# The last 512 columns of the second layer as two blocks of 256, in two banks

## The chip, the cores and the metric

The kernel runs on all 8 cores of one Trainium2 chip, each with 4 of the 32 samples and nothing exchanged between cores. The metric is the device time of the slowest core, in microseconds (us). The names in the profile: PE is TensorE (matmuls), PEld its loading of stationary operands, DVE is VectorE, ACT is ScalarE, POOL is GpSimd, SP is SyncE, which here only issues DMAs. L933 is line 933 of the kernel.

## The reference, cut to what matters

```python
x = x + ffn0(conv0(x))               # grouped 9-tap conv, then gate/up/down layers with low-rank parts
y = att_mixed(x)                     # per sample a 64x64 matrix (agg_w) mixed by a softmax, and a bias agg_b:
                                     #   out = einsum('boi,bih->boh', agg_w, x) + agg_b
logits = y.reshape(T, H) @ router_weight.T + router_bias      # T rows of H = 1024, 64 experts
scores = softmax(logits); topk_w, topk_idx = top_k(scores, 8)
w_dense = zeros.at[rows, topk_idx].add(topk_w)
out = x + y * sum(topk_w) + w_dense @ expert_bias
```

A core holds 4 samples of 64 channels, that is 256 rows of 1024 columns. Everything is float32. The second layer of `ffn0` ("down", 2752 to 1024) is the part that the change cuts differently.

## The kernel before, in words

**Tiling.** The 256 rows are two pairs p = 0, 1 of 128 rows (two samples each). The 1024 columns are blocks d = 0, 1 of 512, one PSUM bank each (a bank holds 128 x 512 float32). `PARTS` lists the parts n in which the work behind the second layer is done: 0 = (pair 0, columns 0 to 511), 1 = (0, 512 to 1023), 2 = (1, 0 to 511), 3 = (1, 512 to 767), 4 = (1, 768 to 1023). So parts 3 and 4 are already 256 columns wide for the work behind the sum, while the sum itself is made for both at once.

**Stages.** First the convolution and its turning; then the first layer (`layer`, L815 to L821) in units of 128 hidden rows, each weight split into a high and a low part in fp32r, matmuls 256 columns wide; then the second layer. A sum of the second layer (`second`, L867 to L869) has five slots s of three matmuls (high by high, high by low, low by high) and two ending matmuls (`second_ends`, L875 and L877), 17 in all, each 512 wide.

**Behind the sum of a part**, always in this order:

1. `residual(n)` on DVE (L557): x1 = sum + x, into SBUF; raises `x1_ok`.
2. `mix_turned(n)` on PE (L890): x1 times the mixed matrix `agg`, which also turns it, one operation of 128 columns per tile (two records each in the profile); then `turned(n)` on ACT (L427) copies it to `flT`.
3. `scores` on PE (L912), one operation per tile of 128 into the router's bank (two records each). For parts 0 and 1 it goes by expert (L921), is copied by ACT (L490) and turned back into rows (L906, L929).
4. When all scores of a pair are there (`lg_ps`), routing: `logits_max` (L563), `exps` on ACT (L437, L441), `route` on DVE (L569 to L582), of which the operation at L578 writes `kept` (raises `kept_ok`).
5. `turn_weights(p)` on PE (L933) turns `kept`, ACT copies it (L445) to `wT`, and `bias_mix(n)` on PE (L943, L944) multiplies it with the expert biases, split in two.
6. Beside this `turn_back` on PE (L900), `flat` on ACT (L432) and `scale` on DVE (L588) make x1 + y * sum(topk_w); `finish(n)` (L596) adds the biases and SP stores the part (L309).

**What sets the order.** Each engine has one instruction list in the order in which it is written, and counts semaphores; nothing is planned at run time. PE's list around the change (L1027 to L1051): `second` of part 2, `mix_turned(0)` and `(1)`, slot 0 of the last sum, scores of parts 0 and 1, `turn_back(0, d)`, `mix_turned(2)`, `scores_by_row(0)` (it raises `lg_ps` for pair 0), slots 1 to 4 of the last sum, `turn_weights(0)`, `score_bias(1)`, one tile of scores of part 2, the two ends of the last sum, `bias_mix(0)`, `bias_mix(1)`, `mix_turned(3)`, `mix_turned(4)`, the other seven tiles of scores, `turn_back(1, d)`, six small matmuls that keep PE busy (L739), `turn_weights(1)`, `bias_mix(2)` to `(4)`. DVE's list: `residual` 0 to 2, `logits_max(0)`, `route(0)`, `scale(0, d)`, `residual(3)`, `residual(4)`, `finish(0)`, `finish(1)`, `logits_max(1)`, `route(1)`, `scale(1, d)`, `finish(2)` to `(4)`.

The function that computes a part's columns and the banks:

```python
PARTS[-1:] = [(PAIRS - 1, slice(a, a + BANK // 2)) for a in (L - BANK, L - BANK // 2)]
def ffn_bank(p, d):
    return (4, 5, 0, 1)[2 * p + d]
```

Of the kernel before, what the change touches and what calls it, by code (L numbers as in the profile page):

```python
# [16 lines left out]
P = 128  # L17
BANK = 512
# [7 lines left out]
F = L // FOLD  # L26
# [3 lines left out]
ND = L // BANK  # L30
# [44 lines left out]
def build(nc, packA, packB, packC, pick_d, xq_d, ash_d, w_d, b_d, a2_d, w2_d, eb_d, out):  # L75
    with ExitStack() as ctx:
# [152 lines left out]
        def columns(p):  # L229
            return slice(p * P, (p + 1) * P)  # L230

        def ffn_bank(p, d):
            return (4, 5, 0, 1)[2 * p + d]

        def mix_bank(n):
            return (0, 4, 1, 6, 2)[n]

        def flT_bank(n):
            return (6, 7, 6, 7, 3)[n]

        def flat_bank(p, d):
            return (2, 3, 2, 7)[2 * p + d]

        def router_bank(p):
            return 4 + p
# [5 lines left out]
        def wait_w2(eng, s):  # L251

            eng.wait_ge(w2L_ok, s + 1)
# [9 lines left out]
        def part(n):  # L263

            p, cols = PARTS[n]
            at = cols.start % BANK
            return p, cols, range(cols.start // P, cols.stop // P), slice(at, at + cols.stop - cols.start)


        @block.sync  # L270
# [80 lines left out]
        def _(act):  # L351
# [70 lines left out]
                act.activation(hsH[:, s], hf[:, s], ACT.Copy).then_inc(hsH_ok, 1)  # L422

            def turned(n):
                p, cols, tiles, _ = part(n)
                act.wait_ge(flT_ps, n + 1)
                act.activation(flT[:, p, tiles.start:tiles.stop].rearrange("p t n -> p (t n)"), ps[:, flT_bank(n), 0:len(tiles) * P],  # L427
                               ACT.Copy).then_inc(flT_ok, 1)
# [76 lines left out]
        def _(dve):  # L505
# [46 lines left out]
                dve.tensor_tensor(hsL[:, s], hf[:, s], hsH[:, s].bitcast(F32), ALU.subtract).then_inc(hsL_ok, 1)  # L552

            def residual(n):
                p, cols, _, own = part(n)
                dve.wait_ge(ffn_ps, 2 * p + cols.start // BANK + 1)
                dve.tensor_tensor(x1[:, p, cols].rearrange("p (q n) -> p q n", n=F),  # L557
                                  ps[:, ffn_bank(p, cols.start // BANK), own].rearrange("p (q n) -> p q n", n=F),
                                  xq[:, p, cols.start // F:cols.stop // F, PAD:PAD + F], ALU.add).then_inc(x1_ok, 1)

            def logits_max(p):
# [22 lines left out]
            def scale(p, d):  # L584
                cols = slice(d * BANK, (d + 1) * BANK)
                dve.wait_ge(wsum_ok, p + 1)
                dve.wait_ge(flat_ok, 2 * p + d + 1)
                dve.scalar_tensor_tensor(fl[:, p, cols], fl[:, p, cols], sm[:, p, 4:5], x1[:, p, cols], ALU.mult, ALU.add)\  # L588
                    .then_inc(scaled, 1)

            def finish(n):
                p, cols, _, _ = part(n)
                d = cols.start // BANK
                dve.wait_ge(scaled, 2 * p + d + 1)
                dve.wait_ge(mix_ps, n + 1)
                dve.scalar_tensor_tensor(fl[:, p, cols], ps[:, mix_bank(n), 0:cols.stop - cols.start], sm[:, p, 2:3], fl[:, p, cols], ALU.mult,  # L596
                                         ALU.add).then_inc(fin_ok, 1)
# [119 lines left out]
            residual(2)  # L717
            logits_max(0)
            route(0)
            scale(0, 0)  # L720
            scale(0, 1)
            residual(3)
            residual(4)
            finish(0)
            finish(1)
# [9 lines left out]
        def _(pe):  # L735
# [120 lines left out]
                                    stop=(at >= UNITS - NQD), skip_group_check=True)  # L856
                return ins

            def second(p, d, slots):
                to = ps[:, ffn_bank(p, d), :]  # L860
                cols = slice(d * BANK, (d + 1) * BANK)
                for s in slots:
                    if p == 0 and d == 0:
                        pe.wait_ge(hsL_ok, s + 1)
                        wait_w2(pe, s)
                    hi, lo = hsH[:, s, columns(p)], hsL[:, s, columns(p)]
                    pe.matmul(to, hi, w2H[:, s, cols], start=(s == 0), stop=False)  # L867
                    pe.matmul(to, hi, w2L[:, s, cols], start=False, stop=False)  # L868
                    pe.matmul(to, lo, w2H[:, s, cols], start=False, stop=False)  # L869

            def second_ends(p, d, part):
                to = ps[:, ffn_bank(p, d), :]
                cols = slice(d * BANK, (d + 1) * BANK)
                if part == 0:
                    pe.matmul(to, remA[:, columns(p)], w2H[:, FULL, cols], start=False, stop=False)  # L875
                else:
                    pe.matmul(to, remB[:, columns(p)], w2L[:, FULL + 1, cols], start=False, stop=True).then_inc(ffn_ps, 1)  # L877

            def mix_turned(n):

                p, _, tiles, _ = part(n)
# [12 lines left out]
            def turn_back(p, d):  # L894

                pe.wait_ge(flT_ok, (1, 2, 3, 5)[2 * p + d])
                if (p, d) == (1, 0):
                    pe.wait_ge(flat_ok, 1)
                for t in range(LT // ND):
                    ins = pe.transpose(ps[:, flat_bank(p, d), t * P:(t + 1) * P], flT[:, p, d * LT // ND + t, :], B("ident"))  # L900
                ins.then_inc(flat_ps, 1)
# [4 lines left out]
                pe.matmul(ps[:, router_bank(p), EXP:2 * EXP], B("ident"), score0[:, p], start=True, stop=False)  # L906

            def scores(n, own=slice(None)):
                p, _, tiles, _ = part(n)
                pe.wait_ge(flT_ok, n + 1)  # L910
                for t in tiles[own]:
                    ins = pe.matmul(ps[:, router_bank(p), EXP:2 * EXP], flT[:, p, t, :], rwT[:, t, :], start=False, stop=(t == LT - 1))  # L912
                if t == LT - 1:
                    ins.then_inc(lg_ps, 1)

            def scores_by_expert(n):

                p, _, tiles, _ = part(n)
# [14 lines left out]
                pe.transpose(ps[:, router_bank(p), P:2 * P], kept[:, p].bitcast(F32).rearrange("p a e -> p (a e)"), B("ident")).then_inc(wT_ps, 1)  # L933

            def bias_mix(n):
                p, cols, _, _ = part(n)
                pe.wait_ge(wT_ok, p + 1)
                if n == 0:
                    pe.wait_ge(eb_ok, 1)
                if n != 1:  # L940
                    pe.wait_ge(*((x1_ok, 3), None, (x1_ok, 5), (flT_ok, 3), (flat_ok, 3))[n])
                to = ps[:, mix_bank(n), 0:cols.stop - cols.start]
                pe.matmul(to, wT[:, p], ebH[:, cols], start=True, stop=False)  # L943
                pe.matmul(to, wT[:, p], ebL[:, cols], start=False, stop=True).then_inc(mix_ps, 1)  # L944
# [56 lines left out]
            pe.wait_ge(h_ok, UNITS - 2)  # L1001
            z2_units(range(UNITS - 2))
            for s in range(FULL - 1):
                for d in range(ND):
                    second(0, d, range(s, s + 1))
# [4 lines left out]
            for d in range(ND):  # L1010
                second(0, d, range(FULL - 1, FULL))
            pe.wait_ge(rem_ok, 2)
            wait_w2(pe, FULL)
            for d in range(ND):
                second_ends(0, d, 0)
            pe.wait_ge(z2s_ok, 1)
            pe.matmul(ps[LOW:LOW + QD, 7, 0:TOK], C("sel"), z2s[:], start=True, stop=True).then_inc(z2sum_ps, 1)
            second(1, 0, range(2))
            pe.wait_ge(z2_ok, 1)
            for d in range(ND):  # L1020
                second_ends(0, d, 1)
            second(1, 0, range(2, FULL))
            for half in range(2):
                second_ends(1, 0, half)
            for n in range(2):
                mix_turned(n)
            second(1, 1, range(1))  # L1027
            for n in range(2):
                scores_by_expert(n)
            for d in range(ND):  # L1030
                turn_back(0, d)
            mix_turned(2)
            scores_by_row(0)
            second(1, 1, range(1, FULL))
            turn_weights(0)
            score_bias(1)
            scores(2, slice(0, 1))
            for half in range(2):
                second_ends(1, 1, half)
            bias_mix(0)  # L1040
            bias_mix(1)
            mix_turned(3)
            mix_turned(4)
            scores(2, slice(1, None))
            scores(3)
            scores(4)
            for d in range(ND):
# [126 lines left out]
```

## Time and profile before

| | us |
|---|---|
| median of 3 runs | 98.68 (98.57 to 98.97) |
| the profiled execution's own time | 99.08 |
| its span on the slowest core (core 5) | 97.3 |
| spans of the eight cores | 95.8 to 97.3 |
| PE busy / PEld busy | 90.3 (93%) / 76.4 (79%) |
| DVE / ACT / POOL busy | 62.6 / 47.6 / 11.7 |

The span runs from the first to the last instruction of a core; the execution's own time has 1.78 us more around it. Busy times are averages over stages with different limits, so the stretch from 76 us to the end, in which the changed code runs, has to be read by itself. A matmul's duration in the profile reaches beyond the start of the next, as matmuls are pipelined: what a matmul costs in a row of them is the distance between two starts.

### The profile page before, as it was taken

The numbers are of one execution on the slowest core, as the hardware profiler recorded it, in microseconds if no ns is written. First come the engines' busy times: TensorE is split into PE (matmuls) and PEld (weight loads), VectorE is DVE, ScalarE is ACT, GpSimd is POOL, SyncE is SP. The second block draws the span as 40 slices with busy tenths as digits, with TensorE's granted clock in tenths as the row PEclk, the third lists the DMA queues.
The fourth block names the chain that finished last, engine by engine and source line by source line (L and its number), as shares of the span: only waits on it lengthen the run. The fifth ranks groups of instructions, "written<-read, shape, count | busy, mean of one in ns | idle before, by whom it ended". The sixth has DMA issues, their size and how long they took to land.

```text
span 97.3 us, 1906 instructions; the slowest of 8 cores (95.8 to 97.3 us)
## 1 busy us (share of the span) xinstructions
PE 90.3 (93%) x752; PEld 76.4 (79%) x752; DVE 62.6 (64%) x130; ACT 47.6 (49%) x92; POOL 11.7 (12%) x23
## 2 busy tenths in 40 slices
PE   5999999998699999999999999999999999999540
PEld 5999776587698889889988987677657779789430
DVE  0164312649998988698968788969444900774790
ACT  5012445498588755967787367900000046413800
POOL 7100000030000000000000000009988000000000
PEclk9999999999999999999999999999999999999996
DMA  2989999999999999991000000000000000003205
GB/s 30 303 170 256 250 274 229 401 364 303 310 293 357 325 333 320 325 327 54 0 7 0 0 0 0 0 0 7 0 0 0 0 0 0 0 0 113 109 3 213
DMA packets 5296, 13.80 MB, mean 142 GB/s; under 512 B 756, under 2 KB 1656, under 8 KB 5288
## 3 DMA queue, kind: packets, MB, share of 16 engines
q1 hardware_dynamic: 5144, 13.42, 44.4%
q10 hardware_dynamic: 144, 0.26, 0.8%
q8 instruction: 6, 0.10, 0.4%
q14 instruction: 2, 0.02, 0.1%
HBM read 12.64 MB, written 1.05 MB: 141 GB/s over the span
## 4 chain that ended last, share of the span: by engine, by line
issue 44%; PE 15%; DMA 13%; SPq 11%; POOL 9%; DVE 3%; ACT 1%; DVEq 1%; POOLq 0%
DMA pc<-packC 13%; PE ps L890 4%; SPq L273 3%; POOL mixed L332 3%; SPq L280 3%; SPq L291 2%; POOL mixed L334 2%; POOL mixed L336 2%; PE ps L912 2%; PE ps L867 1%; PE ps L943 1%; POOL agg L339 1%; PE ps L869 1%; PE ps L868 1%; SPq L285 1%
## 5 line engine op out<-in xcount | busy, mean ns | idle before, releaser
L815 PE MATMUL ps<-xsH,wL 128*128 128x256 f32 x88 | 24.1, 296 | 0.0
L816 PE MATMUL ps<-xsH,wH 128*128 128x256 f32 x88 | 22.7, 280 | 0.0
L815 PEld LDWEIGHTS ps<-xsH,wL 128*128 128x128 f32 x88 | 16.5, 187 | 1.4
L821 PE MATMUL ps<-xsL,wH 128*128 128x256 f32 x88 | 17.5, 279 | 0.0
L816 PEld LDWEIGHTS ps<-xsH,wH 128*128 128x128 f32 x88 | 16.6, 188 | 0.0
L821 PEld LDWEIGHTS ps<-xsL,wH 128*128 128x128 f32 x88 | 13.5, 187 | 0.0
L402 ACT ACTIVATE hr<-ps 128x256 f32<-128x256 f32 x22 | 8.2, 382 | 9.6 <-PE ps L821 8.3
L524 DVE TENSOR_TENSOR wL<-wraw,wH 128x1024 fp32r<-128x1024 f32 x9 | 11.0, 1223 | 2.3 <-ACT wH L389 2.3
L427 ACT ACTIVATE flT<-ps 128x512 f32<-128x512 f32 (+1 forms) x5 | 2.5, 509 | 16.8 <-PE ps L890 16.7
L389 ACT ACTIVATE wH<-wraw 128x1024 fp32r<-128x1024 f32 x10 | 10.5, 1052 | 0.1
L739 PE MATMUL ps<-warm 128*128 128x128 bf16 x110 | 9.6, 265 | 1.0 <-POOL warm L315 1.0
L540 DVE TENSOR_TENSOR hr<-hr,ps 128x256 f32<-128x256 f32 x22 | 8.8, 418 | 2.5 <-PE ps L821 2.5
L739 PEld LDWEIGHTS ps<-warm 128*128 128x128 bf16 x110 | 9.2, 122 | 1.0 <-POOL warm L315 1.0
L867 PE MATMUL ps<-w2H,hsH 128*128 128x512 f32 x20 | 8.5, 424 | 0.0
L332 POOL TENSOR_TENSOR mixed<-pc,attB 128x520 f32<-128x520 f32 x2 | 3.0, 1480 | 45.3 <-issue 45.2
L869 PE MATMUL ps<-w2H,hsL 128*128 128x512 f32 x20 | 7.9, 396 | 0.0
L868 PE MATMUL ps<-w2L,hsH 128*128 128x512 f32 x20 | 7.9, 394 | 0.0
L407 ACT ACTIVATE w2H<-w2raw 128x1024 fp32r<-128x1024 f32 x6 | 6.3, 1049 | 0.0
L607 DVE TENSOR_TENSOR w2L<-w2raw,w2H 128x1024 fp32r<-128x1024 f32 x5 | 6.0, 1216 | 0.0
L867 PEld LDWEIGHTS ps<-w2H,hsH 128*128 128x128 f32 x20 | 3.8, 188 | 1.4 <-DVE hsL L552 0.4
L748 PE MATMUL ps<-xs,pb 128*64 128x256 f32 x40 | 4.8, 384 | 0.0
L807 PE MATMUL ps<-zT,BT 12*128 12x256 f32 x44 | 4.0, 370 | 0.7 <-DVE zT L659 0.7
(149 smaller groups left out, 138.6 us busy)
## 6 DMA issues: line engine op xcount, KB each, us to landing
wraw<-w SPq DMA_DIRECT2D x10, 512.0 KB, 12.4
w2raw<-w SPq DMA_DIRECT2D x7, 512.0 KB, 19.0
out<-fl SPq DMA_DIRECT2D x3, 256.0 KB, 2.7
pc<-packC SPq DMA_DIRECT2D x1, 596.0 KB, 12.3
xq<-xq SPq DMA_DIRECT2D x2, 264.0 KB, 4.6
xq<-xq SPq DMA_DIRECT2D x4, 132.0 KB, 5.2
wraw<-w SPq DMA_DIRECT2D x2, 256.0 KB, 7.0
ebn<-eb SPq DMA_DIRECT2D x1, 512.0 KB, 18.5
```

What stands on the lines that cost most here:

```text
L389: act.activation(wH[:, i % WRING], wraw[:, i], ACT.Copy).then_inc(wH_ok, 1)
L402: act.activation(hr[:, 2 * i + e], ps[:, 4 * (i % 2) + 2 * e, 0:TOK], ACT.Silu).then_inc(gate_ok, 1)
L407: act.activation(to, w2raw[:, s], ACT.Copy).then_inc(w2H_ok, 1)
L524: dve.tensor_tensor(wL[:, i], wraw[:, i], wH[:, i % WRING].bitcast(F32), ALU.subtract).then_inc(wL_ok, 1)
L540: dve.tensor_tensor(hr[:, at], hr[:, at], ps[:, 4 * (i % 2) + 2 * e + 1, 0:TOK], ALU.mult).then_inc(h_ok, 1)
L739: pe.matmul(ps[:, bank, 0:P], warm[:], warm[:], start=True, stop=True)
L815: pe.matmul(bank(i, q), lo, xsH[:, f], start=(f == 0 and not last), stop=False)
L816: pe.matmul(bank(i, q), hi, xsH[:, f], start=False, stop=False)
L821: ins = pe.matmul(bank(i, q), wH[:, i % WRING, at:at + P], xsL[:, f], start=False, stop=(last and f == FT - 1))
L867: pe.matmul(to, hi, w2H[:, s, cols], start=(s == 0), stop=False)
L868: pe.matmul(to, hi, w2L[:, s, cols], start=False, stop=False)
L869: pe.matmul(to, lo, w2H[:, s, cols], start=False, stop=False)
```

## The change: the last block's sum in two halves

The sum of pair 1, columns 512 to 1023, was one accumulation of 17 matmuls of 512 columns into bank 1. It becomes two accumulations of 17 matmuls of 256 columns, part 3 into bank 1 and part 4 into bank 2. `second` and `second_ends` take the part n instead of (p, d). Part 3 is summed whole before part 4 begins. Between them stand `turn_weights(0)`, `score_bias(1)` and two tiles of scores of part 2; among the slots of part 4 stand `bias_mix(0)` and `mix_turned(3)`; behind part 4 come the other two tiles of part 2's scores, `bias_mix(1)`, `mix_turned(4)` and the scores of parts 3 and 4. On DVE `residual(3)` is put ahead of `scale(0, d)`. Some banks are dealt out anew, with the waits that belong to them.

```diff
-        def ffn_bank(p, d):
-            return (4, 5, 0, 1)[2 * p + d]
+        def ffn_bank(n):
+            return (4, 5, 0, 1, 2)[n]
 
         def mix_bank(n):
-            return (0, 4, 1, 6, 2)[n]
+            return (0, 4, 2, 6, 3)[n]
 
         def flT_bank(n):
             return (6, 7, 6, 7, 3)[n]
 
         def flat_bank(p, d):
-            return (2, 3, 2, 7)[2 * p + d]
+            return (2, 3, 1, 7)[2 * p + d]
...
             def residual(n):
-                p, cols, _, own = part(n)
-                dve.wait_ge(ffn_ps, 2 * p + cols.start // BANK + 1)
+                p, cols, _ = part(n)
+                dve.wait_ge(ffn_ps, n + 1)
                 dve.tensor_tensor(x1[:, p, cols].rearrange("p (q n) -> p q n", n=F),
-                                  ps[:, ffn_bank(p, cols.start // BANK), own].rearrange("p (q n) -> p q n", n=F),
+                                  ps[:, ffn_bank(n), 0:cols.stop - cols.start].rearrange("p (q n) -> p q n", n=F),
                                   xq[:, p, cols.start // F:cols.stop // F, PAD:PAD + F], ALU.add).then_inc(x1_ok, 1)
...
             residual(2)
             logits_max(0)
             route(0)
+            residual(3)
             scale(0, 0)
             scale(0, 1)
-            residual(3)
             residual(4)
             finish(0)
             finish(1)
...
-            def second(p, d, slots):
-                to = ps[:, ffn_bank(p, d), :]
-                cols = slice(d * BANK, (d + 1) * BANK)
+            def second(n, slots):
+                p, cols, _ = part(n)
+                to = ps[:, ffn_bank(n), 0:cols.stop - cols.start]
                 for s in slots:
-                    if p == 0 and d == 0:
+                    if n == 0:
                         pe.wait_ge(hsL_ok, s + 1)
                         wait_w2(pe, s)
+                    if n == 4 and s == 0:
+                        pe.wait_ge(flat_ok, 1)
                     hi, lo = hsH[:, s, columns(p)], hsL[:, s, columns(p)]
                     pe.matmul(to, hi, w2H[:, s, cols], start=(s == 0), stop=False)
                     pe.matmul(to, hi, w2L[:, s, cols], start=False, stop=False)
                     pe.matmul(to, lo, w2H[:, s, cols], start=False, stop=False)
 
-            def second_ends(p, d, part):
-                to = ps[:, ffn_bank(p, d), :]
-                cols = slice(d * BANK, (d + 1) * BANK)
-                if part == 0:
+            def second_ends(n, half):
+                p, cols, _ = part(n)
+                to = ps[:, ffn_bank(n), 0:cols.stop - cols.start]
+                if half == 0:
                     pe.matmul(to, remA[:, columns(p)], w2H[:, FULL, cols], start=False, stop=False)
                 else:
                     pe.matmul(to, remB[:, columns(p)], w2L[:, FULL + 1, cols], start=False, stop=True).then_inc(ffn_ps, 1)
 
             def mix_turned(n):
...
                 if (p, d) == (1, 0):
-                    pe.wait_ge(flat_ok, 1)
+                    pe.wait_ge(x1_ok, 4)
...
-                    pe.wait_ge(*((x1_ok, 3), None, (x1_ok, 5), (flT_ok, 3), (flat_ok, 3))[n])
+                    pe.wait_ge(*((x1_ok, 3), None, (x1_ok, 5), (flT_ok, 3), (flT_ok, 5))[n])
...
             for n in range(2):
                 mix_turned(n)
-            second(1, 1, range(1))
+            second(3, range(2))
             for n in range(2):
                 scores_by_expert(n)
             for d in range(ND):
                 turn_back(0, d)
...
             mix_turned(2)
             scores_by_row(0)
-            second(1, 1, range(1, FULL))
+            second(3, range(2, FULL))
+            for half in range(2):
+                second_ends(3, half)
             turn_weights(0)
             score_bias(1)
-            scores(2, slice(0, 1))
+            scores(2, slice(0, 2))
+            second(4, range(2))
+            bias_mix(0)
+            second(4, range(2, 4))
+            mix_turned(3)
+            second(4, range(4, FULL))
             for half in range(2):
-                second_ends(1, 1, half)
-            bias_mix(0)
+                second_ends(4, half)
+            scores(2, slice(2, None))
             bias_mix(1)
-            mix_turned(3)
             mix_turned(4)
-            scores(2, slice(1, None))
             scores(3)
             scores(4)
             for d in range(ND):
```

The other places pass a part's number where they passed (p, d); parts 0 to 2 keep their banks for the sum, their width of 512 and their order.

## Rows read from the trace of the kernel before

**Rows 1.** Waits from 76 us on: engine, line, waited for: us, times, longest.

```profile
DVE sm L563 <- PE ps L912: 1.3, 1, 1.3
...
PE ps L933 <- DVE kept L578: 0.7, 1, 0.7
DVE x L557 <- PE ps L877: 0.6, 1, 0.6
```

**Rows 2.** Busy times in two stretches, the granted clock (PEclk) behind them.

```profile
core 5: us, PE busy (x) PEld busy (x) DVE busy (x) ACT busy (x) POOL busy (x), PEclk, DMA share, GB/s
82.45:89.90 7.45, 7.45 (x49) 6.62 (x49) 4.86 (x16) 2.20 (x7) 0.00 (x0) 1.00 0.10 37
89.90:94.80 4.90, 2.69 (x21) 2.02 (x19) 4.26 (x14) 2.10 (x6) 0.00 (x0) 1.00 0.14 55
```

**Rows 3.** PE in order: start, us, line, out<-in, count, [idle before].

```profile
82.45 0.48 PE L867 MATMUL ps<-w2H,hsH 128*128 128x512 f32 x1
82.77 0.39 PE L868 MATMUL ps<-w2L,hsH 128*128 128x512 f32 x1
...
85.10 0.40 PE L869 MATMUL ps<-w2H,hsL 128*128 128x512 f32 x1
85.33 0.27 PE L933 MATMUL ps<-pb,kept 128*128 128x128 f32 x1
85.44 0.33 PE L906 MATMUL ps<-score,pb 128*128 128x64 f32 x2
85.61 0.39 PE L912 MATMUL ps<-pc,flT 128*128 128x64 f32 x2
85.81 0.48 PE L875 MATMUL ps<-w2H,remA 128*128 128x512 f32 x1
...
86.35 0.40 PE L943 MATMUL ps<-ebH,wT 128*128 128x512 f32 x1
...
87.28 1.05 PE L890 MATMUL ps<-agg,x 128*128 128x128 f32 x8
88.16 1.67 PE L912 MATMUL ps<-pc,flT 128*128 128x64 f32 x14
89.67 1.05 PE L900 MATMUL ps<-pb,flT 128*128 128x128 f32 x8
...
91.71 0.33 PE L933 MATMUL ps<-pb,kept 128*128 128x128 f32 x1 [0.65 <-DVE kept L578]
```

**Rows 4.** DVE in order, same columns.

```profile
82.68 0.23 DVE L563 TENSOR_REDUCE sm<-ps 128x1 f32<-128x64 f32 x1 [4.99 <-PE ps L929]
...
84.18 0.29 DVE L578 SCALAR_TENSOR_TENSOR kept<-rep,ex 128x128 fp32r<-128x128 f32 x1
...
86.55 0.76 DVE L557 TENSOR_TENSOR x<-ps,xq 128x256 f32<-128x256 f32 x2 [0.56 <-PE ps L877]
87.22 1.40 DVE L596 SCALAR_TENSOR_TENSOR fl<-ps,sm,fl 128x512 f32<-128x512 f32 x2
89.87 0.23 DVE L563 TENSOR_REDUCE sm<-ps 128x1 f32<-128x64 f32 x1 [1.25 <-PE ps L912]
...
91.36 0.29 DVE L578 SCALAR_TENSOR_TENSOR kept<-rep,ex 128x128 fp32r<-128x128 f32 x1
...
93.25 1.53 DVE L596 SCALAR_TENSOR_TENSOR fl<-ps,sm,fl 128x512 f32<-128x512 f32 x3
```

**Rows 5.** ACT in order, same columns.

```profile
80.96 1.27 ACT L432 ACTIVATE fl<-ps,agb 128x512 f32<-128x512 f32 x2 [0.30 <-PE ps L900]
...
85.64 0.28 ACT L445 ACTIVATE wT<-ps 128x128 fp32r<-128x128 f32 x1 [1.52 <-PE ps L933]
87.92 0.83 ACT L427 ACTIVATE flT<-ps 128x256 f32<-128x256 f32 x2 [2.00 <-PE ps L890]
```

**Rows 6.** PE in the first layer, six matmuls of 256 columns apart.

```profile
50.62 0.28 PE L815 MATMUL ps<-xsH,wL 128*128 128x256 f32 x1
...
51.33 0.28 PE L815 MATMUL ps<-xsH,wL 128*128 128x256 f32 x1
```

More of the change, by code:

```diff
@@ L265, in part @@
             p, cols = PARTS[n]
-            at = cols.start % BANK
-            return p, cols, range(cols.start // P, cols.stop // P), slice(at, at + cols.stop - cols.start)
+            return p, cols, range(cols.start // P, cols.stop // P)
         @block.sync
@@ L424, in turned @@
             def turned(n):
-                p, cols, tiles, _ = part(n)
+                p, cols, tiles = part(n)
                 act.wait_ge(flT_ps, n + 1)
@@ L869, in second @@
                     pe.matmul(to, lo, w2H[:, s, cols], start=False, stop=False)
-            def second_ends(p, d, part):
-                to = ps[:, ffn_bank(p, d), :]
-                cols = slice(d * BANK, (d + 1) * BANK)
-                if part == 0:
+            def second_ends(n, half):
+                p, cols, _ = part(n)
+                to = ps[:, ffn_bank(n), 0:cols.stop - cols.start]
+                if half == 0:
                     pe.matmul(to, remA[:, columns(p)], w2H[:, FULL, cols], start=False, stop=False)
@@ L879, in mix_turned @@
             def mix_turned(n):
-                p, _, tiles, _ = part(n)
+                p, _, tiles = part(n)
                 pe.wait_ge(x1_ok, n + 1)
@@ L908, in scores @@
             def scores(n, own=slice(None)):
-                p, _, tiles, _ = part(n)
+                p, _, tiles = part(n)
                 pe.wait_ge(flT_ok, n + 1)
@@ L916, in scores_by_expert @@
             def scores_by_expert(n):
-                p, _, tiles, _ = part(n)
+                p, _, tiles = part(n)
                 pe.wait_ge(flT_ok, n + 1)
@@ L935, in bias_mix @@
             def bias_mix(n):
-                p, cols, _, _ = part(n)
+                p, cols, _ = part(n)
                 pe.wait_ge(wT_ok, p + 1)
@@ L1003, in _ @@
             for s in range(FULL - 1):
-                for d in range(ND):
-                    second(0, d, range(s, s + 1))
+                for n in range(ND):
+                    second(n, range(s, s + 1))
                 if s == 1:
@@ L1009, in _ @@
             router_sums()
-            for d in range(ND):
-                second(0, d, range(FULL - 1, FULL))
+            for n in range(ND):
+                second(n, range(FULL - 1, FULL))
             pe.wait_ge(rem_ok, 2)
             wait_w2(pe, FULL)
-            for d in range(ND):
-                second_ends(0, d, 0)
+            for n in range(ND):
+                second_ends(n, 0)
             pe.wait_ge(z2s_ok, 1)
             pe.matmul(ps[LOW:LOW + QD, 7, 0:TOK], C("sel"), z2s[:], start=True, stop=True).then_inc(z2sum_ps, 1)
-            second(1, 0, range(2))
+            second(2, range(2))
             pe.wait_ge(z2_ok, 1)
-            for d in range(ND):
-                second_ends(0, d, 1)
-            second(1, 0, range(2, FULL))
+            for n in range(ND):
+                second_ends(n, 1)
+            second(2, range(2, FULL))
             for half in range(2):
-                second_ends(1, 0, half)
+                second_ends(2, half)
             for n in range(2):
                 mix_turned(n)
-            second(1, 1, range(1))
+            second(3, range(2))
             for n in range(2):
```

1 line of the change is left out of this document (removed).

## The prediction, made before the result was known

> **What bounds the kernel now.** I read the page first (PE is busy 93% of the span), then the waits behind 76 us, then the busy times of the stretch in question, then PE, DVE and ACT instruction by instruction. The reader is to see four things. Nobody keeps PE waiting until pair 1's routing: the only wait of PE on DVE in the list is that of the second `turn_weights` [rows 1]. From 82.45 us, where the rest of the last sum begins, to 89.90 us PE is busy 7.45 us of 7.45 at full granted clock [rows 2]. DVE on the contrary waits for PE twice there: 0.56 us for the end of the last sum, and 1.25 us for the last score, upon which `logits_max(1)` starts at 89.87 us [rows 4]. And everything behind that (routing, turning of the weights, biases, `finish` at 93.25 us, stores) hangs on this one moment. So up to the last score the end is set by the sum of PE's work in its list, in order. What takes work from PE ahead of the last score, or a wait out of its list, helps; moving work within the list gains nothing, as there is no hole to fill. I therefore keep a ledger of PE from 82.45 us to the start of `turn_back(1, 0)` right behind the last score: 89.67 - 82.45 = 7.22 us before [rows 3].
>
> **Prices.** Ten 512-wide matmuls lie between 82.77 and 85.10 us: 0.233 us each [rows 3]. Six 256-wide ones lie between 50.62 and 51.33 us, each with its own weights and in the same number format: 0.118 us each [rows 6]. The first fp32r matmul behind float32 ones costs more: 82.77 - 82.45 = 0.32 us where 0.233 is usual, 0.087 us on top (the two ends, 0.54 us from 85.81 to 86.35 us, show 0.07) [rows 3]. Two records of `turn` cost 0.22 us a tile (eight in 0.88 us), two of `scores` 0.216 us a tile (fourteen in 1.51 us), `turn_weights` 0.11, `score_bias` 0.17, one `bias_mix` of 512 columns 0.466 (two in 0.93) [rows 3].
>
> **What changes before 82.45 us.** PE does six 256-wide matmuls for three 512-wide ones, 0.01 us; DVE's and ACT's lists are the same. The router's scores of pair 0 come at the same moment, and DVE's maximum at 82.68 us. The ledger can start at 82.45 us.
>
> **Step 1, narrower matmuls.** 17 x (2 x 0.118 - 0.233) = 0.05 us more. The bound below is 0 (the PE work is the same number of columns); the bound above is 0.1 us, since six starts in 0.71 us leave 0.002 us a matmul for rounding.
>
> **Step 2, `turn_weights(0)` has lost its cover: the largest term.** `kept` of pair 0 is written at 84.18 + 0.29 = 84.47 us [rows 4]. Before, twelve matmuls of 512 columns (2.88 us) stood between `scores_by_row(0)` and `turn_weights(0)`, which came at 85.33 us, 0.86 us after `kept` [rows 3]. Now nine matmuls and two ends of 256 columns stand there: 0.118 + 0.087 for the first, ten more at 0.118, so PE is through at 82.45 + 0.205 + 1.18 = 83.84 us. Behind pair 1's `kept` (91.65 us) PE starts 0.06 us later at 91.71 us, and this matmul takes 0.33 us instead of 0.27, since its weights are loaded with nothing beside them [rows 3, 4]. So the turning starts at 84.53 us, the next instruction is 0.06 us late once more: 0.69 + 0.06 = 0.75 us lost. Queued behind it on PE is everything else that leads to the last score. DVE's route can't be faster, its inputs are the same. Bounds: 0.6 us (starts as dense as 0.118, no reload) to 0.85 us.
>
> **Step 3, more changes of format.** The fp32r stretches that begin behind float32 ones are two before (82.45 and 85.81 us). After the change they are four: slot 2 of part 3, slot 0 of part 4, slot 4 of part 4 (behind `mix_turned(3)`), and `bias_mix(1)` (behind `scores(2)`). 2 x 0.087 = 0.17 us. Bounds 0 and 0.2.
>
> **Step 4, the last copy is late.** In the old list seven tiles of scores lie behind the last turning, so ACT's copies are covered. In the new one only the two tiles of part 3 (0.43 us) lie between `mix_turned(4)` and the scores of part 4. From the first matmul of `mix_turned(3)` to the start of ACT's copy it took 87.92 - 87.28 = 0.64 us, a copy half of 0.83, 0.42 us [rows 3, 5]. PE would be ready 0.44 + 0.43 = 0.87 us after the turning begins; the copy is done at 0.64 + 0.42 = 1.06, plus 0.06 to be seen and 0.06 for weights not loaded ahead, both as in step 2: 1.18, hence 0.31 us. Bounds 0.1 (the single copy is shorter) and 0.4.
>
> **What else was moved and costs nothing, with its cover.** `second(4)` waits for `flat_ok` 1: ACT's `flat` is over at 80.96 + 1.27 = 82.23 us and the wait stands at about 85.3 [rows 5]. `bias_mix(0)` needs `wT`, which ACT finishes 0.59 us after `turn_weights` starts (85.92 against 85.33); between them lie 1.5 us of bias, two tiles and six matmuls. `residual(3)` goes ahead of `scale(0, d)`: it starts when route ends, about 84.6 us, is done by 85.0, and `mix_turned(3)` comes at 87.3. If it weren't there yet, it would cost up to its own 0.38 us. `scale(0, d)` then ends about 86.4 us, and DVE waits for part 4's sum. That ends at about 88.4 us; `residual(4)` takes 0.2 + 0.38 us; `mix_turned(4)` comes 0.43 + 0.55 us after it. `finish(0)` and `finish(1)`, 0.70 us each [rows 4], now stand behind that, and end at about 90.4 us, before the last score at 91.1; without this 0.7 us they would hold up `logits_max(1)`. Their stores start 1.7 to 2.5 us later than before, still some 3 us ahead of the last ones. `bias_mix(2)` to `(4)` find other banks, long free.
>
> **The sum.** 7.22 + 0.05 + 0.75 + 0.17 + 0.31 = 8.50 us: the last score is 1.28 us later, `logits_max(1)` at 91.15 instead of 89.87 us. Behind it nothing changes (from 89.87 us to the end the list is the same on every engine), so span 97.3 + 1.28 = 98.6 us, execution 99.08 + 1.28 = 100.36 us. The profiled execution lies 0.40 us above the median; that offset stays, and the forecast against the median is 98.68 + 1.28 = 99.96 us.
>
> **Rivals.** (a) *Hidden slack, not slower.* The records of PE overlap, so a busy PE need not be working. A score's matmul has 64 columns but its records are as far apart (0.108 us) as those of the turning with 128 (0.11 us) [rows 3]. If all 22 starts between 87.28 and 89.67 us were spaced by waits for copies and residuals instead of by PE, at half the distance there would be 22 x 0.055 = 1.2 us of slack, which the new order would fill: 98.68 + 1.28 - 1.2 = 98.8 us. It decides from 0.8 us of slack on (98.68 + 0.48, not to be told from no change). For it: the spacing doesn't go with the columns. Against it: the spacing is even over fourteen records, also for part 2, whose copy was there long before, and `score_bias` shows 0.17 us for two with no copy to wait for. (b) *Overlap wins, faster.* If the road behind the last sum set the end (DVE's residual, turning, copy, scores), half of it would now run beside part 4: 0.38 + 0.42 us off and the wait of step 2 hidden, 98.68 - 0.8 = 97.9 us. Against it: DVE waits 0.56 us for PE, PE not at all. The Trainium skill (Perfetto Trace Analysis, Optimizing Tensor Performance, Matmuls) says that independent groups should go to different banks so that the emptying of one overlaps the matmuls of the next; by that rule the change is for the better, and the trace before shows no idle PE from which it could win. (c) *Narrow matmuls are dearer.* If each 256-wide matmul needed the 0.187 us that a weight load lasts, the eleven of part 3 would just fill the wait of step 2, and the 17 of part 4 would add 17 x 0.07 = 1.2 us, with the six ahead 0.4 more: some 101.3 us. Against it: 0.118 us in the first layer, with a load for each [rows 6]. The Trainium skill (TensorE: Matmul & The Clock Gate, Back-to-back issue gap) gives about 81 ns per matmul at 128 columns and 131 ns at 512 for a stream of loads and matmuls; two of 256 would thus cost 31 to 131 ns more than one of 512, and 17 of them 0.5 to 2.2 us. The trace doesn't agree: 233 ns at 512, 118 at 256. (d) *The wait lowers PE's clock.* Against it: after the 0.65 us hole at 91.71 us the stretch still shows 1.00 [rows 2, 3]; if the 6.2 us from the wait to the last score ran at half clock, the time would be some 106 us.
>
> **Chances.** The forecast with its bounds (0.7 to 1.55 us more: 99.4 to 100.2) 0.82; (a) 0.07; (b) 0.03; (c) 0.06; (d) 0.02. Some 0.2 us of scatter comes on top (half the spread of the three runs). The range 99.2 to 100.5 leaves out (b), (c), (d) and most of (a). What can't be told from no change is within 0.5%, 98.19 to 99.17: faster 0.03, same 0.06, slower 0.91.
>
> **What would show it.** Step 2: PE's `turn_weights(0)` carries an idle time of about 0.4 to 0.7 us that DVE's `kept` ends, where before it had none. Step 1: starts in the last sum 0.118 us apart. Step 3: four first matmuls 0.2 us or more from the next. Step 4: the scores of part 4 come about 0.3 us behind those of part 3, with an idle time or a gap between starts released by ACT's copy. The sum: `logits_max(1)` 1.2 us later and an unchanged stretch behind it. It is wrong if `turn_weights(0)` shows no wait, if PE's starts close up elsewhere (a), or if DVE's `finish(1)` is still running when the last score comes.

## The result and the profile after

The median is 100.13 us (4 runs, 99.88 to 100.27) against 98.81 us of the kernel before (4 runs in the same comparison): ratio 1.0133, 95% interval 1.0100 to 1.0166, so 1.0 to 1.6 us slower. The forecast was 99.96 us, 1.28 us slower, range 99.2 to 100.5. The profiled execution took 100.27 us, its span 98.4 us on core 4, against 99.08 and 97.3. In some executions the cores of one die are slowed in a part of the span; the ratios leave those executions out, and every trace below is read on a core whose stretch from 75 us on they don't touch.

The waits of the kernel after from 76 us on (engine, line, waited for: us, times, longest; a line number is one lower than before on DVE and ACT, one higher on PE):

```profile
DVE x L556 <- PE ps L878: 2.3, 1, 2.3
...
PE ps L934 <- DVE kept L577: 1.2, 2, 0.7
...
DVE sm L562 <- PE ps L913: 0.7, 1, 0.7
...
PEld ps L913 <- ACT flT L426: 0.2, 1, 0.2
```

Where `turn_weights` waited once before (0.7 us, [rows 1]), it now waits twice, 1.2 us in all. And there is a line that the kernel before did not have: PE's weight load for the scores waits for ACT's copy `flT`. DVE waits for the last score for 0.7 instead of 1.3 us, as `finish(0)` and `finish(1)` now stand right ahead of it.

PE of the kernel after, in order, from the same point as [rows 3] (start, us, line, out<-in, count, [idle before]):

```profile
82.44 0.37 PE L868 MATMUL ps<-w2H,hsH 128*128 128x256 f32 x1
82.64 0.28 PE L869 MATMUL ps<-w2L,hsH 128*128 128x256 f32 x1
...
83.66 0.28 PE L878 MATMUL ps<-w2L,remB 128*128 128x256 f32 x1
84.50 0.33 PE L934 MATMUL ps<-pb,kept 128*128 128x128 f32 x1 [0.56 <-DVE kept L577]
84.67 0.33 PE L907 MATMUL ps<-score,pb 128*128 128x64 f32 x2
84.84 0.61 PE L913 MATMUL ps<-pc,flT 128*128 128x64 f32 x4
85.26 0.36 PE L868 MATMUL ps<-w2H,hsH 128*128 128x256 f32 x1
...
87.22 0.61 PE L891 MATMUL ps<-agg,x 128*128 128x128 f32 x4
87.59 0.36 PE L868 MATMUL ps<-w2H,hsH 128*128 128x256 f32 x1
...
88.14 0.28 PE L878 MATMUL ps<-w2L,remB 128*128 128x256 f32 x1
88.26 0.55 PE L913 MATMUL ps<-pc,flT 128*128 128x64 f32 x4
88.63 0.48 PE L944 MATMUL ps<-ebH,wT 128*128 128x512 f32 x1
...
89.17 0.61 PE L891 MATMUL ps<-agg,x 128*128 128x128 f32 x4
89.62 1.29 PE L913 MATMUL ps<-pc,flT 128*128 128x64 f32 x8
90.75 1.04 PE L901 MATMUL ps<-pb,flT 128*128 128x128 f32 x8
```

The ledger of the prediction, from slot 2 of part 3 to `turn_back(1, 0)`, is 90.75 - 82.44 = 8.31 us, where [rows 3] give 7.22: 1.09 us more. The reader is to see the hole ahead of L934, and the eight score records that take 1.13 us from 89.62 on, though fourteen took 1.51 us before.

The same on DVE, against [rows 4]:

```profile
82.66 0.22 DVE L562 TENSOR_REDUCE sm<-ps 128x1 f32<-128x64 f32 x1 [4.99 <-PE ps L930]
...
84.16 0.29 DVE L577 SCALAR_TENSOR_TENSOR kept<-rep,ex 128x128 fp32r<-128x128 f32 x1
...
88.81 1.40 DVE L595 SCALAR_TENSOR_TENSOR fl<-ps,sm,fl 128x512 f32<-128x512 f32 x2
90.95 0.23 DVE L562 TENSOR_REDUCE sm<-ps 128x1 f32<-128x64 f32 x1 [0.75 <-PE ps L913]
```

Routing of pair 0 is as long as it was (82.66 to 84.45 us); `logits_max(1)` starts at 90.95 instead of 89.87 us. Behind it all is alike: span end minus this start is 7.4 us in both. The chain of work that ended last (start, us, what) goes over the last copy as well:

```profile
89.34 0.46 PE ps L891 x4
89.80 0.02 issue
89.82 0.39 ACT flT L426
90.21 0.04 issue
90.25 0.67 PE ps L913 x4
```

Before, this part of the chain was PE alone. And the busy times of the ledger's stretch (columns as in [rows 2]): PE 7.67 of 8.31 us, at full granted clock.

```profile
82.44:90.75 8.31, 7.67 (x61) 7.15 (x61) 4.74 (x15) 2.20 (x7) 0.00 (x0) 1.00 0.05 17
```

### The profile page after: what moved, and what is told of

Read it like the earlier page. It is cut to its first block, busy times and chain, and to the rows that moved or that the text cites. A ratio compares the mean times of both kernels' runs of the same rounds, so it can differ in the third digit from the quotient of the medians.

```text
span 98.4 us, 1940 instructions; the slowest of 8 cores (97.3 to 98.4 us)
## 1 busy us (share of the span) xinstructions
PE 90.7 (92%) x769; PEld 77.4 (79%) x769; DVE 62.5 (64%) x130; ACT 47.6 (48%) x92; POOL 11.7 (12%) x23
## 4 chain that ended last, share of the span: by engine, by line
issue 45%; PE 14%; DMA 12%; SPq 10%; POOL 9%; DVE 4%; ACT 2%; DVEq 1%; POOLq 0%
DMA pc<-packC 12%; PE ps L891 4%; POOL mixed L331 3%; SPq L272 3%; SPq L279 3%; POOL mixed L333 2%; SPq L290 2%; POOL mixed L335 2%; PE ps L913 2%; PE ps L944 1%; POOL agg L338 1%; SPq L284 1%; PE ps L901 1%; PE ps L922 1%; PE ps L945 1%
## 5 line engine op out<-in xcount | busy, mean ns | idle before, releaser
L868 PE MATMUL ps<-w2H,hsH 128*128 128x512 f32 (+1 forms) x25 | 9.5, 379 | 0.0
L870 PE MATMUL ps<-w2H,hsL 128*128 128x512 f32 (+1 forms) x25 | 8.7, 349 | 0.0
L869 PE MATMUL ps<-w2L,hsH 128*128 128x512 f32 (+1 forms) x25 | 8.7, 348 | 0.0
L868 PEld LDWEIGHTS ps<-w2H,hsH 128*128 128x128 f32 x25 | 4.7, 189 | 1.4 <-DVE hsL L551 0.4
L870 PEld LDWEIGHTS ps<-w2H,hsL 128*128 128x128 f32 x25 | 4.7, 189 | 0.7
L869 PEld LDWEIGHTS ps<-w2L,hsH 128*128 128x128 f32 x25 | 4.7, 189 | 0.5
```

## The experiments

Times are compared as ratios to the kernel before, run beside it on the same chip. Since the effects are 0.1 to 1%, each run is also read in its trace by one distance, called the stretch: from the start of `residual(0)` to the start of `logits_max(1)` on DVE, 14.06 us before (75.81 to 89.87) and 15.15 after (75.80 to 90.95). It is read on core 5, for the kernel after on core 4, for e12 on core 3. The stretch does not see everything that makes the time: `residual(0)` itself starts at 74.36 to 75.81 us on the eight cores of the kernel before, and the time is that of the slowest core.

| kernel | stretch, us | ratio to before (95%) |
|---|---|---|
| before | 14.06 | 1 |
| after | 15.15 | 1.0133 (1.0100 to 1.0166) |
| e1_cover | 14.48 | 1.0015 (1.0001 to 1.0030) |
| e2_tail | 15.08 | 1.0109 (1.0090 to 1.0129) |
| e3_both | 14.26 | 1.0017 (1.0002 to 1.0032) |
| e4_width | 14.12 (14.00 on five cores) | 1.0010 (0.9995 to 1.0025) |
| e5_extra_before | 14.51 | 1.0040 (1.0026 to 1.0053) |
| e6_extra_hole | 15.16 | 1.0102 (1.0076 to 1.0128) |
| e7_format | 15.13 | 1.0109 (1.0077 to 1.0141) |
| e8_residual_back | 15.13 | 1.0106 (1.0075 to 1.0138) |
| e9_ordered | 14.19 | 1.0020 (0.9966 to 1.0074) |
| e10_hole_filled | 13.85 | 0.9987 (0.9941 to 1.0033) |
| e11_hole_again | 13.86 | 0.9974 (0.9925 to 1.0023) |
| e12_before_filled | 13.67 | 0.9955 (0.9914 to 0.9997) |

The theory: PE's list up to the last score sets the end, and the 1.09 us are two waits on PE, for `kept` (0.79 us) and for the copy of part 4 (0.27). The rivals: slack on PE that a better order fills (a), dearer narrow matmuls (c).

**e1_cover: give the wait for `kept` its cover back.**

```diff
+            second(4, range(3))
             turn_weights(0)
             score_bias(1)
             scores(2, slice(0, 2))
-            second(4, range(2))
             bias_mix(0)
-            second(4, range(2, 4))
+            second(4, range(3, 4))
```

> The kernel after, with three slots (nine matmuls) of part 4's sum moved ahead of turn_weights(0), score_bias(1) and the two tiles of scores; nothing else. Theory of PE's ledger: the wait for kept (turning at 84.50 us, PE through at about 83.78) is covered by 1.05 us of matmuls, so the 0.78 us lost there come back, the idle time before L934 goes from 0.56 to 0, and from the start of slot 2 of part 3 to turn_back(1, 0) it is 7.5 instead of 8.31 us; about 99.3 us against 98.8 of before. Rival (hidden slack, or the road behind part 4's sum sets the end): the wait filled slack, so covering it brings less than 0.3 us and later waits take its place, 99.8 us or more.

PE on core 5, where routing of pair 0 had ended at 83.61 us:

```profile
83.93 0.28 PE L870 MATMUL ps<-w2H,hsL 128*128 128x256 f32 x1
84.05 0.27 PE L934 MATMUL ps<-pb,kept 128*128 128x128 f32 x1
84.16 0.33 PE L907 MATMUL ps<-score,pb 128*128 128x64 f32 x2
```

No idle time, and 0.27 instead of 0.33 us for the turning. From `logits_max(0)` to `logits_max(1)` it is 7.56 us (81.83 to 89.39) instead of 8.29: 0.73 us back, where 0.78 was expected; part 3's starts were 0.118 us apart here and 0.113 in the kernel after, which is the other 0.05. (The granted clock reads 0.95 in this stretch and 1.00 in the other traces; on this core the 512-wide matmuls of part 2 are 0.231 us apart, as in them.) The ratio falls from 1.0133 to 1.0015. That is even more than the trace gives (14.48 against 14.06 us would be 1.004); this difference of 0.1 to 0.4 us between times and trace I can't explain; that cores start `residual(0)` 1.5 us apart may be a part of it, which is not shown. That the wait is most of the loss is shown by this run, and by e6 from the other side; there is no slack that it had filled.

**e2_tail: cover the last copy.**

```diff
             scores(2, slice(2, None))
-            bias_mix(1)
+            scores(3, slice(0, 1))
             mix_turned(4)
-            scores(3)
+            bias_mix(1)
+            scores(3, slice(1, None))
             scores(4)
```

> The kernel after, with one tile of part 3's scores ahead of mix_turned(4), and bias_mix(1) and the other tile behind it; the wait for kept stays. Ledger: the wait of the scores of part 4 for ACT's copy (0.27 us by the distances between starts) is covered, 8.31 goes to 8.05 us and the time to some 99.85 us. The rival, that the copy isn't what spaces the last eight records: no change of the ledger, 100.1 us. Also possible: finish(1) on DVE, behind a later bias_mix(1), ends just when the last score comes and gives back up to 0.1 us.

PE and then DVE of this run:

```profile
88.22 0.78 PE L913 MATMUL ps<-pc,flT 128*128 128x64 f32 x6
88.90 0.71 PE L891 MATMUL ps<-agg,x 128*128 128x128 f32 x4
89.37 0.48 PE L944 MATMUL ps<-ebH,wT 128*128 128x512 f32 x1
...
89.92 0.83 PE L913 MATMUL ps<-pc,flT 128*128 128x64 f32 x6
90.58 1.04 PE L901 MATMUL ps<-pb,flT 128*128 128x128 f32 x8
```

```profile
88.42 0.42 DVE L556 TENSOR_TENSOR x<-ps,xq 128x256 f32<-128x256 f32 x1 [2.27 <-PE ps L878]
...
90.19 0.75 DVE L595 SCALAR_TENSOR_TENSOR fl<-ps,sm,fl 128x512 f32<-128x512 f32 x1 [0.68 <-PE ps L945]
90.85 0.22 DVE L562 TENSOR_REDUCE sm<-ps 128x1 f32<-128x64 f32 x1
```

The six score records take 0.67 us, 0.11 each, so the copy hardly holds them now: it had been the spacing of the last eight. But the ledger fell by 0.15 us only (82.42 to 90.58: 8.16), not by 0.27. `residual(4)` is done at 88.84 us and `mix_turned(4)` starts at 88.90, its first record 0.21 us from the next instead of 0.11 and the score ahead of it 0.18 instead of 0.11: about 0.17 us that the kernel after did not have. And `finish(1)` runs up to `logits_max(1)`, which shows no idle time and starts 0.27 us behind PE's 90.58 instead of 0.20. One wait went and small ones came. The time (99.86 us, expected 99.85) can't tell: e6 to e8, whose stretch is that of the kernel after, were measured at 99.82 to 99.92 us.

**e3_both and e9_ordered: both covers.** The first edit is in both; e3 has the tail of e2, e9 the second edit.

```diff
+            second(4, range(3))
             turn_weights(0)
             score_bias(1)
             scores(2, slice(0, 2))
-            second(4, range(2))
-            bias_mix(0)
-            second(4, range(2, 4))
             mix_turned(3)
-            second(4, range(4, FULL))
+            bias_mix(0)
+            second(4, range(3, FULL))
```

```diff
             for half in range(2):
                 second_ends(4, half)
-            scores(2, slice(2, None))
             bias_mix(1)
+            scores(2, slice(2, 3))
             mix_turned(4)
+            scores(2, slice(3, None))
             scores(3)
```

> Both covers at once, and mix_turned(3) right behind the scores of part 2, so that there are two changes of number format less than in the kernel after. Ledger: 8.31 - 0.78 - 0.27 = 7.26 us, with 0.04 us for the format changes less: 7.2 us as before the change (7.22): 98.8 us, no difference from before. If overlap of residual, turning and scores with the second block is worth something by itself, it shows here: the time would be 98.3 us or less. If splitting costs something beside the two waits, it is above 99.1 us.

> As the kernel with both covers, but bias_mix(1) right behind part 4's ends (no change of format), one tile of part 2's scores ahead of mix_turned(4) and all other scores behind it. In the kernel with both covers, PE still waited some 0.1 us for residual(4), and finish(1) ended 0.04 us after the last score. Ledger: both are gone, 7.36 becomes 7.15 to 7.2 us (before: 7.22), no difference from before beyond 0.1%: 98.85 us. If the overlap itself were worth something it would be below 98.5 us.

Both come close to before, neither beats it: 14.26 and 14.19 us against 14.06, ratios 1.0017 and 1.0020 (e9's interval of 1% decides nothing; its trace does). The expectation of 7.2 us for e3's ledger missed: it is 7.36 (82.02 to 89.38), by the same two small waits as in e2. In e9 `finish(1)` is out of the way (DVE waits 0.62 us for the last score), but `mix_turned(4)` starts only 0.06 us after `residual(4)` has ended, and its first weight load starts together with it (87.90 us), where in the kernel after it starts 0.23 us ahead:

```profile
87.91 0.71 PE L891 MATMUL ps<-agg,x 128*128 128x128 f32 x4
88.45 1.30 PE L913 MATMUL ps<-pc,flT 128*128 128x64 f32 x10
89.59 1.04 PE L901 MATMUL ps<-pb,flT 128*128 128x128 f32 x8
```

0.54 us for four records and 1.14 for ten, where 0.44 (in the kernel after) and 1.08 (at the 0.108 us of [rows 3]) would be expected. The overlap of residual, turning and scores with the second block, for which the order was made, is worth nothing here: with both waits covered the kernel is 0.13 to 0.20 us behind the kernel before in the trace, and 0.19 behind e4 below, which has the same narrow sums in the old order (14.19 against 14.00 us, on cores with the same spacing of starts).

**e4_width: the split alone, in the order of before (shown against the kernel before).**

```diff
-            second(1, 1, range(1))
+            second(3, range(1))
...
-            second(1, 1, range(1, FULL))
+            second(4, range(1))
+            for s in range(1, FULL):
+                for n in (3, 4):
+                    second(n, range(s, s + 1))
...
-            for half in range(2):
-                second_ends(1, 1, half)
+            for n in (3, 4):
+                for half in range(2):
+                    second_ends(n, half)
```

> The split alone: the sums of parts 3 and 4 in two banks with 34 matmuls of 256 columns, but slot by slot side by side, with the rest of the order of before (turn_weights behind 24 matmuls, both parts' ends together, residual(3) behind scale). Ledger: no cover is lost; 7.22 us with 0.05 more at most, 98.8 us, same as before. Rival (narrow matmuls are dearer, 31 to 131 ns for each of 17 pairs): 99.4 to 101 us. Rival, that the two waits explain all of the loss, is the same as the first here; if the time is as long as after (100.1) the loss sits in the width and not in the waits.

Two starts of PE on core 2 with 24 steps of narrow matmuls between them:

```profile
82.36 0.28 PE L870 MATMUL ps<-w2H,hsL 128*128 128x256 f32 x1
...
85.08 0.28 PE L870 MATMUL ps<-w2H,hsL 128*128 128x256 f32 x1
```

(85.08 - 82.36) / 24 = 0.113 us a step, so two narrow ones take 0.227 us where a wide one takes 0.233. That holds for five of the eight cores, and their stretch is 14.00 or 14.01 us. On the other three (core 5 among them) the step is 0.118 us and the stretch 14.12. The kernel before has 14.05 or 14.06 on all eight, so the split alone makes the stretch 0.06 us shorter on five cores and 0.06 longer on three; the ratio is 1.0010 with 1 in its interval. Rival (c) is out: the loss is not in the width.

**e5_extra_before and e6_extra_hole: the same 0.47 us of work, once in the busy list and once in the hole.** In the kernel before:

```diff
             bias_mix(0)
+            for w in (ebH, ebL):
+                pe.matmul(ps[:, mix_bank(1), :], wT[:, 0], w[:, BANK:], start=True, stop=True)
             bias_mix(1)
```

In the kernel after:

```diff
                 second_ends(3, half)
+            pe.wait_ge(flat_ok, 1)
+            for w in (w2H, w2L):
+                pe.matmul(ps[:, ffn_bank(4), :], hsH[:, 0, columns(1)], w[:, 0, BANK:], start=True, stop=True)
             turn_weights(0)
```

> The kernel before, with two more matmuls of 512 columns (wT by ebH, wT by ebL, into the bank that bias_mix(1) starts anew) between bias_mix(0) and bias_mix(1), all in PE's busy stretch. Ledger: each costs its 0.233 us, logits_max(1) is 0.47 us later and the time 99.3 us. Hidden slack (rival a): the copies and residuals behind it cover them, and the time stays at 98.8 us.

> The kernel after, with two more matmuls of 512 columns (a product of slot 0 into bank 2, which part 4 starts anew) between the ends of part 3 and turn_weights(0), in the hole in which PE waits for kept. If the hole is a real wait of 0.72 us, they cost nothing: the idle time before L934's matmul falls by 0.47 us, ledger 8.31, 100.1 us. If PE's queue is the bound there and not kept, 100.6 us.

In the list they cost 0.45 us (14.51 against 14.06; ratio 1.0040, 0.3 to 0.5 us). In the hole they cost nothing (15.16 against 15.15; 1.0102). PE of e6 on core 0:

```profile
83.50 0.39 PE L1040 MATMUL ps<-w2H,hsH 128*128 128x512 f32 x1
83.72 0.40 PE L1040 MATMUL ps<-w2L,hsH 128*128 128x512 f32 x1
84.22 0.33 PE L934 MATMUL ps<-pb,kept 128*128 128x128 f32 x1
84.39 0.33 PE L907 MATMUL ps<-score,pb 128*128 128x64 f32 x2
```

`kept` ended at 84.17 us here, and the turning starts 0.05 us later with or without the extra work. So before the change PE had no slack at this place (rival a is out), and after it has a hole.

**e7_format: one change of number format less.**

```diff
-            scores(2, slice(2, None))
             bias_mix(1)
+            scores(2, slice(2, None))
             mix_turned(4)
```

> The kernel after, with bias_mix(1) ahead of the scores of part 2 (tiles 2 and 3), right behind part 4's ends: one change from float32 to fp32r matmuls less. By my prediction's price that is 0.087 us less between the ends and mix_turned(4). By the distances in the trace after, where the last float32 record before such a change is followed after 0.04 instead of 0.11 us, the net price is 0.02 us. To be read in the starts; too small for the time (100.1).

PE of e7 on core 2:

```profile
87.88 0.39 PE L944 MATMUL ps<-ebH,wT 128*128 128x512 f32 x1
...
88.34 0.55 PE L913 MATMUL ps<-pc,flT 128*128 128x64 f32 x4
88.73 0.66 PE L891 MATMUL ps<-agg,x 128*128 128x128 f32 x4
89.23 1.29 PE L913 MATMUL ps<-pc,flT 128*128 128x64 f32 x8
```

From the last matmul of part 4's sum to the first scores of part 3 it is 1.47 us (87.76 to 89.23), in the kernel after 1.48 (88.14 to 89.62); the whole stretch is 15.13 against 15.15. So the swap is worth 0.01 to 0.02 us. But it moves two borders, not one. `scores` and `bias_mix(1)` together take 0.84 us here (87.88 to 88.73) and 0.91 in the kernel after (88.26 to 89.17): the change of format less gives 0.07. The four turning records that now stand right behind scores take 0.50 us instead of 0.45, because the first is 0.165 us from the next instead of 0.110. That is no wait for `residual(4)`, which had ended at 88.51: in e3 it is the same 0.165 for `mix_turned(3)` behind scores, 0.67 us after its residual. What a change of format costs thus depends on what stands ahead of it, and no run here varies it alone.

**e8_residual_back: `residual(3)` behind `scale(0, d)` again.**

```diff
             route(0)
-            residual(3)
             scale(0, 0)
             scale(0, 1)
+            residual(3)
```

> The kernel after, with residual(3) on DVE behind both scale(0, d) again. By the ledger it is done at about 86.3 us and mix_turned(3) comes at 87.2, so nothing changes: ledger 8.31 us, 100.1 us. If the residual of part 3 were on the road, up to 1.4 us more.

`residual(3)` ran from 85.85 to 86.27 us on core 0, `mix_turned(3)` came at 87.17: stretch 15.13 us, ratio 1.0106. This edit of the change costs and brings nothing.

**e10_hole_filled, e11_hole_again, e12_before_filled: is there something the split can do?** Ahead of `mix_turned(0)` PE stands still for 0.29 us in the kernels so far, until `residual(0)`, which on DVE stands behind an operation that waits for GpSimd's `agb`. A narrow slot fits there. e10 and e11 are e9 with the first edit below; e12 is e4 with both (there the first edit takes out `second(3, range(1))`).

```diff
+            second(3, range(1))
             for n in range(2):
                 mix_turned(n)
-            second(3, range(2))
+            second(3, range(1, 2))
...
-            second(4, range(1))
-            for s in range(1, FULL):
+            second(4, range(2))
+            for s in range(2, FULL):
```

> The same, with slot 0 of part 3 (three matmuls of 256 columns, 0.35 us) moved ahead of mix_turned(0), where in all kernels PE stands still for about 0.29 us (its matmul before it starts at 76.03 us, mix_turned(0) at 76.55) until residual(0), which waits for GpSimd's agb. Three narrow matmuls fit this hole, three of 512 columns (0.70 us) would not. Ledger: 0.25 to 0.29 us less from there to the last score, so 98.6 us against 98.89 of before, 0.25 to 0.3% faster. Rival: scores_by_expert then comes before its copy (79.24 us) and gives the same back; no difference.

> The same kernel as e10_hole_filled once more, since the times of that comparison scattered by 2% and decide nothing. In its trace the stretch from residual(0) to logits_max(1) was 13.85 us against 14.06 before and 15.15 after. Ledger: 0.2 to 0.3 us faster than before, ratio 0.997 to 0.998.

> The order of before with the narrow sums side by side (as in e4_width) and slot 0 of part 3 ahead of mix_turned(0), slot 1 behind mix_turned(1). All covers are those of before; only the 0.29 us hole ahead of mix_turned(0) is filled. Ledger: 14.12 us of e4_width less 0.29 = 13.8 us from residual(0) to logits_max(1), about 0.25 us faster than before. If it equals e10_hole_filled, the new order of the change gives nothing of its own, and all that the split can give is that a narrow piece fits a short hole.

PE of e12 on core 3; before, `mix_turned(0)` came 0.52 us behind the start of the last matmul of part 2, with nothing between:

```profile
74.68 0.40 PE L878 MATMUL ps<-w2L,remB 128*128 128x512 f32 x1
74.92 0.28 PE L868 MATMUL ps<-w2H,hsH 128*128 128x256 f32 x1
...
75.26 1.99 PE L891 MATMUL ps<-agg,x 128*128 128x128 f32 x16
```

Now it comes after 0.58 us with three matmuls between. The stretch is 13.67 us in e12 against 14.00 for e4 (cores with the same step of 0.113 to 0.114 us), and 13.85 and 13.86 in the two runs of e10's kernel against 14.19 for e9: the hole gives 0.33 to 0.34 us in either order, the three matmuls of 0.113 us. And in either pair the order of the change is 0.18 or 0.19 us behind that of before. The times of these two comparisons scattered by 2%, for the kernel before too, so e10 and e11 don't prove a gain (0.9987, 0.9974, both with 1 inside). e12's interval leaves 1 out by a hair, 0.9955 (0.9914 to 0.9997), which is weak as one of three tries; it is in step with the 0.39 us of the trace (14.06 against 13.67), which is what shows the gain. The kernel that is ahead of both has the order of before and not that of the change.

## Why the prediction was right, and where it was not

The sign, the place and the size of the largest term came out; the sum in the trace was 0.19 us too large, 0.13 of it from step 3 and 0.07 from step 1.

- **What bounds.** That PE's list up to the last score sets the end: shown by e5 (0.47 us of work added there costs 0.45) and by the unchanged 7.4 us behind `logits_max(1)`. But "moving work within the list gains nothing, as there is no hole to fill" holds from 82.45 us on only: 6 us earlier, ahead of `mix_turned(0)`, there was a hole, and moving a narrow slot into it gave 0.33 us (e12).
- **Step 1, narrower matmuls,** +0.05 us: mis-sized. From the starts, the 28 narrow ones of the ledger took 3.24 us without the load at a format change, the 14 wide ones 3.26: -0.02 us. The price of 0.118 us from the first layer [rows 6] holds for part 4 (0.117) but part 3 ran at 0.113 to 0.114 on six cores and 0.118 on two. The sum was outside the bounds I gave (0 to 0.1), if only just. By an estimate from the figures of the Trainium skill (TensorE: Matmul & The Clock Gate, Back-to-back issue gap) a pair would have been 31 to 131 ns dearer than a wide matmul; e4 shows pairs 6 ns cheaper on five cores and 3 ns dearer on three, so here the measurement decides.
- **Step 2, the lost cover,** +0.75 us: 84.67 - (83.66 + 0.113 + 0.11) = 0.79 us, and 0.73 us back when the cover is restored (e1).
- **Step 3, changes of format,** +0.17 us: mis-sized. The first matmul behind float32 ones does take 0.20 instead of 0.12 us. But the float32 groups ahead are shorter than their prices: four records of turning 0.37 us (87.22 to 87.59) against 0.44, and four of scores 0.37 (88.26 to 88.63) against 0.43. I had booked one side of the border only. Net 0.04 us for two. The size of the second saving rests on the average price of 0.108 us: a group of four scores with float32 behind it takes 0.39 (e7), as the first score behind other work is followed after 0.06 us.
- **Step 4, the last copy,** +0.31 us: eight score records in 1.13 instead of 0.86 us (at 0.108 each), 0.27. The copy started 0.65 us after the turning, as before, and took 0.38 instead of 0.42.
- **What was to cost nothing** did cost nothing: `scale(0, d)`, `finish(0)` and `finish(1)` ended at 90.21 us, 0.74 ahead of the last maximum; e8 shows it for `residual(3)`. e2 shows how thin it was: with `bias_mix(1)` later, `finish(1)` does reach the last score.
- **The sum:** -0.02 + 0.79 + 0.04 + 0.27 = 1.08 us against 1.09 of the ledger and 1.28 forecast. The measured 1.0133 is 1.3 us, but the three kernels with the same ledger (e6 to e8) were measured at 1.010 to 1.011, or 1.0 to 1.1 us: the closeness of 99.96 to 100.13 is partly luck of four runs.
- **The rivals.** (a) fell by e5 and e6, (c) by e4, (d) by the full clock over the stretch with the hole in it. For (c) the prediction names some 101.3 us; its own terms, 99.96 + 1.2 + 0.4, make 101.6. (b), the overlap: e3 and e9 show it worth nothing. The Trainium skill (Perfetto Trace Analysis, Optimizing Tensor Performance, Matmuls) advises separate banks so that emptying and matmuls overlap; here they already did: DVE emptied the last bank from 86.55 us on while PE ran `bias_mix` [rows 3, 4], and the two banks gave nothing until a hole was found for the narrow piece (e12).

## What to carry to other kernels

When an engine that sets the end has a list without holes, reordering has nothing to win and, as here, a wait to lose: count for each waiting instruction how much work stands between its producer and it, before and after, and how long the producer's chain is. Here half of the split block gave 1.3 us of cover where the whole gave 2.9, and the producer's chain took 1.8 (82.66 to 84.45 us). Look for holes first; a piece cut to about the length of a hole (0.35 us of work for 0.29) gave 0.33 us, where the finer overlap gave none.

## What the runs showed of the hardware that was not expected

A change from float32 to fp32r matmuls shows a late second start (0.32 instead of 0.233 us at 512 columns, 0.20 instead of 0.118 at 256). Behind a turning it is nearly all paid back: the turning's last record is followed after 0.03 us instead of 0.11. Behind 64-column scores only a third is (0.084 instead of 0.112). A group of scores starts with a record that is followed after 0.06 us instead of 0.11, and a turning right behind scores starts with one of 0.165 instead of 0.110; so which groups are neighbours counts as much as the formats. Why, the traces don't show.

A matmul whose input arrives just in time costs some 0.1 us even without an idle time in the profile. In e9 (core 5) `mix_turned(4)` starts 0.06 us after its residual has ended, its first weight load together with it; its first record is 0.21 us from the next, where 0.165 is usual behind scores, and the score ahead of it 0.16 where 0.11 is usual.

And 256-wide fp32r matmuls start 0.113 or 0.118 us apart, on different cores and in different stretches of one execution, at the same granted clock of 1.00; in e4 this alone makes 14.00 or 14.12 us. What decides between the two was not tested.
